# Attention's output product in three fp32r passes at the head of a slot's projections, and keys always projected into the second transpose bank

**Profiler page.** The page is one execution under the profiler, slowest core; times in us unless marked ns, Lnnn a source line. Parts: engine busy times, 40 slices in busy tenths (PEclk is TensorE's granted clock), DMA queues, the critical chain, the costliest instruction groups (busy, mean ns, idle before and its releaser), DMA issues.

```text
span 1499.2 us, 28760 instructions
## 1 busy us (share of the span) xinstructions
PE 1440.7 (96%) x9664; PEld 961.8 (64%) x9664; DVE 1080.2 (72%) x2413; ACT 811.6 (54%) x1912; POOL 292.7 (20%) x589
## 2 busy tenths in 40 slices
PE   1999999999988999999999999999899999999998
PEld 1666666666655666666666666666566666666665
DVE  5977877787666667676767676766577877787775
ACT  2443334333357777777777777777744334333432
POOL 2100000000013444443444434443400000000000
PEclk9999999999999999999999999999999999999999
DMA  5353333333310000000000000000033333333332
GB/s 183 120 169 111 102 112 107 111 105 111 108 43 1 2 2 2 2 2 1 2 2 2 2 2 2 2 2 2 1 97 112 113 115 107 115 115 113 112 117 84
DMA packets 58853, 97.77 MB, mean 65 GB/s; under 512 B 6145, under 2 KB 15361, under 8 KB 58753
## 3 DMA queue, kind: packets, MB, share of 16 engines
q1 hardware_dynamic: 58752, 96.44, 20.6%
HBM read 92.75 MB, written 3.67 MB: 64 GB/s over the span
## 4 chain that ended last, share of the span: by engine, by line
PE 88%; DVE 5%; ACT 4%; issue 1%; DMA 1%; SPq 0%; ACTq 0%; DVEq 0%
PE banks L374 19%; PE banks L196 14%; PE banks L198 12%; PE banks L197 12%; PE banks L503 9%; PE banks L468 9%; PE banks L489 5%; PE banks L516 3%; PE banks L478 2%; PE banks L336 2%; ACT work L777 2%; PE banks L346 1%; DVE work L1066 1%; DVE work L1094 1%; DVE q_lo L1139 1%
## 5 line engine op out<-in xcount | busy, mean ns | idle before, releaser
L722 ACT ACTIVATE work<-banks 128x512 f32<-128x512 f32 x336 | 200.5, 597 | 462.5 <-PE banks L198 443.4
L374 PE MATMUL banks<-work,wd 128*128 128x512 f32 x672 | 342.8, 593 | 0.3 <-DVE work L1094 0.3
L1066 DVE TENSOR_TENSOR work<-banks,work 128x512 f32<-128x512 f32 x336 | 231.7, 689 | 153.3 <-ACT work L722 148.3
L777 ACT ACTIVATE work<-banks,nmax 128x512 f32<-128x512 f32 (+3 forms) x512 | 263.7, 527 | 39.2 <-DVE nmax L1150 39.2
L1288 POOL TENSOR_SCALAR work<-work,rrec 128x512 f32<-128x512 f32 (+3 forms) x512 | 261.7, 533 | 0.0
L196 PE MATMUL banks<-xT_hi,wg_hi 128*128 (+1 forms) x336 | 247.8, 738 | 0.0
L1094 DVE TENSOR_TENSOR work<-work 128x512 f32<-128x512 f32 x320 | 225.6, 705 | 15.7 <-DVE work L1066 9.1
L1150 DVE TENSOR_REDUCE nmax<-banks 128x2 f32<-128x1024 f32 (+3 forms) x256 | 198.7, 817 | 11.4 <-PE banks L478 7.1
L1165 DVE COPY stage<-banks 128x1024 f32<-128x1024 f32 (+1 forms) x128 | 121.8, 952 | 66.9 <-PE banks L489 66.9
L374 PEld LDWEIGHTS banks<-work,wd 128*128 128x128 f32 x672 | 126.1, 189 | 33.8 <-DVE work L1094 2.3
L196 PE MATMUL banks<-xT_hi,wu_hi 128*128 (+1 forms) x336 | 133.2, 397 | 0.0
(11 more groups left out here) (122 smaller groups left out, 2198.7 us busy)
## 6 DMA issues: line engine op xcount, KB each, us to landing
work<-cw_rows SPq DMA_DIRECT2D x320, 256.0 KB, 3.1
x<-in_x SPq DMA_DIRECT2D x8, 256.0 KB, 7.6
out_rows<-x SPq DMA_DIRECT2D x8, 256.0 KB, 2.2
cw_rows<-cwT SPq DMA_DIRECT2D x16, 96.0 KB, 1.9
stage<-in_w_gate SPq DMA_DIRECT2D x3, 448.0 KB, 5.8
stage<-in_w_up SPq DMA_DIRECT2D x3, 448.0 KB, 6.4
wd<-in_w_down SPq DMA_DIRECT2D x3, 448.0 KB, 8.8
stage<-in_wq SPq DMA_DIRECT2D x1, 512.0 KB, 4.0
```

What stands on the lines that cost most here:

```text
L374: pe.matmul(psY, wd[:, j * P:(j + 1) * P], z[part_slot(j)], start=j == 0, stop=j == HT - 1, skip_group_check=True).then_inc(s["down_ps"], 1)
L722: nc.scalar.activation(silu[j % 2], psG[j % 3], ACT.Silu) \
L777: m = nc.scalar.activation(prob[:, p % 2, i, o:o + w], ps[:, i, so:so + w], ACT.Exp, bias=nmax[:, p % 2, i, qb:qb + 1], accum_out=rsum[:, ...
L1066: tt(gated[j % 3], psU[j % 3], silu[j % 2], ALU.mult) \
```

**Starting point.**

| | before |
|---|---|
| median of 3 runs | 1500.57 us |
| profiled execution, its own time | 1501.53 us |
| span of its profile | 1499.2 us |
| granted TensorE clock, mean | 0.994 |
| TensorE busy (PE) | 1440.7 us, 96% |
| VectorE busy (DVE) | 1080.2 us, 72% |
| ScalarE busy (ACT) | 811.6 us, 54% |
| GpSimd busy (POOL) | 292.7 us, 20% |
| 437 to 1052 us, about the attention stage: PE, DVE, ACT, POOL busy | 601.67, 421.85, 471.00, 256.38 of 615.00 us |
| high part of keys or queries, ScalarE (L755), mean, 437 to 1052 us | 601 ns |
| remainder of queries, VectorE (L1139), mean of 64 | 691 ns |

**Reference program.**

```python
x = x + 0.5 * ffn(layernorm(x))
x = x + attn(layernorm(x))     # attn(h) returns h + softmax(causal(q k^T / 8)) v @ Wo
x = x + 0.5 * ffn(layernorm(x))

def attn(x):                   # 16 heads of 64 columns, S = 512
    q, k, v = ((x @ w).reshape(B, S, 16, 64) for w in (Wq, Wk, Wv))
    scores = einsum('bqhd,bkhd->bhqk', q / 8, k) + causal_mask
    out = einsum('bhqk,bkhd->bqhd', softmax(scores), v).reshape(B, S, 1024)
    return x + out @ Wo
```

**Patch.** The output product becomes three fp32r passes: its weights are split into high and low parts with the other attention weights (ScalarE and GpSimd, late in the first feed-forward), and the context is taken out of PSUM as a high part (ScalarE) and a remainder (VectorE, a new instruction in each slot, behind the copy of the second transpose group). In a slot's order on TensorE the output product now comes first, then keys, values, queries; before, it was keys, values, output product, queries. Keys always go to `psT[:, 1]`, so the queries no longer wait for the keys' remainder; the first transpose group of the slot waits for it instead. The constants of the score mask move from the first transfer into one of their own, issued later.

```diff
-SMALL = 7 * P + E + TB * G * G
+SMALL = P + E + TB * G * G
...
-        attn_w = stage_flat[:, 0:3 * H * DK].rearrange("p (w c) -> p w c", w=3)
+        attn_w = stage_flat[:, 0:4 * H * DK].rearrange("p (w c) -> p w c", w=4)
-        aw = [sb(f"aw_{n}", [P, 3, H * DK], F32R) for n in ("hi", "lo")]
-        wo = sb("wo", [P, H * DK])
+        aw = [sb(f"aw_{n}", [P, 4, H * DK], F32R) for n in ("hi", "lo")]
...
+        half_f32 = work[:, 5 * CH:5 * CH + 6 * P]
...
-        ctx_sum = sb("ctx_sum", [P, CH])
+        ctx_parts = [sb(f"ctx_{n}", [P, CH], F32R) for n in ("hi", "lo")]
...
+        def part_source(which, early):
+            return psT[:, 1 - which, :] if early else psT[:, 1, :] if which else psA
...
-            sp.dma_start(small[:, :], small_in).then_inc(s["consts_loaded"], 16)
+            sp.dma_start(small[:, :], small_in[:, 0:SMALL]).then_inc(s["consts_loaded"], 16)
             load_x(sp, 0)
             sp.dma_start(gate_w[:, :], gate_in).then_inc(s["consts_loaded"], 16)
             sp.dma_start(bias[:, :], bias_in.partition_broadcast(P)).then_inc(s["consts_loaded"], 16)
+            sp.dma_start(half_f32, small_in[:, SMALL:]).then_inc(s["half_loaded"], 16)
...
             def project_out(b, p, first):
                 n = pair(b, p)
-                pe.wait_ge(s["ctx_sb"], n + 1)
+                pe.wait_ge(s["ctx_lo"], n + 1)
...
-                pe.matmul(psO, wo[:, p * P:(p + 1) * P], ctx_sum[:, :], start=p == 0, stop=p == HP - 1,
-                          skip_group_check=True).then_inc(s["out_ps"], 1)
+                c = slice(p * P, (p + 1) * P)
+                mm3(pe, psO, [w[:, 3, c] for w in aw], [t[:, :] for t in ctx_parts], p == 0, p == HP - 1) \
+                    .then_inc(s["out_ps"], 1)
...
-                    if have_q and special:
+                    if have_q:
                         pe.wait_ge(s["k_lo"], n + 3)
...
-                if have_q and not special:
+                if not (first and p < 2):
+                    bo, po = ahead(b, p, -2)
+                    project_out(bo, po, first)
+                if have_q:
+                    if first and p == 0:
+                        pe.wait_ge(s["q_lo"], 2)
+                    else:
+                        pe.wait_ge(s["pT_act"], 2 * n)
                     if p2 == 0:
                         pe.wait_ge(s["a_xT_lo"], b2 + 1)
-                    project(b2, p2, 1, psA)
-
+                    project(b2, p2, 1, psT[:, 1, :])
                 if have_v:
...
                     project_values((parity + (p >= 5)) % 2, (p + 3) % HP, psT[:, 0, :])
                 if have_q and special:
-                    if not have_v:
-                        pe.wait_ge(s["pT_act"], 2 * n)
-                    project(b2, p2, 1, psT[:, 1, :])
-                if not (first and p < 2):
-                    bo, po = ahead(b, p, -2)
-                    project_out(bo, po, first)
-                if have_q and special:
...
                 elif have_q:
-                    pe.wait_ge(s["k_lo"], n + 3)
+                    sums_out()
                 if have_q:
                     project(b2, p2, 0, psA)
...
             def ctx_copy(b, p, early):
...
-                nc.scalar.activation(ctx_sum[:, :], psA, ACT.Copy).then_inc(s["ctx_sb"], 1)
+                nc.scalar.activation(ctx_parts[0][:, :], psA, ACT.Copy).then_inc(s["ctx_hi"], 1)
...
-                if have_q and not special:
+                if have_q:
                     part_hi(*ahead(b, p, 2), 1, False)
                 if have_s:
                     exp(*ahead(b, p, 1), 0, first and p == 0)
                 if have_v:
                     value_copy(*ahead(b, p, 3), first and p < 5, psT[:, 0, :])
-                if have_q and special:
-                    part_hi(*ahead(b, p, 2), 1, False, True)
...
+            def ctx_low(b, p):
+                n = pair(b, p)
+                dve.wait_ge(s["ctx_hi"], n + 1)
+                tt(ctx_parts[1][:, :], psA, f32(ctx_parts[0][:, :]), ALU.subtract).then_inc(s["ctx_lo"], 1)
...
                     pT_copy(*ahead(b, p, -1), 1, first and p < 3)
+                if not (first and p < 2):
+                    ctx_low(*ahead(b, p, -2))
                 row_rec(b, p)
...
-            for w in range(3):
+            for w in range(4):
                 pool.wait_ge(s["aw_hi"], w + 1)
```

More of the change, by code:

```diff
@@ L64, in constants @@
     tie = np.broadcast_to((np.arange(G)[None, :] < np.arange(G)[:, None]), (P, TB, G, G))
-    small = np.concatenate([ident, *halves, iota, tie.reshape(P, -1)], 1)
+    small = np.concatenate([ident, iota, tie.reshape(P, -1), *halves], 1)
     return small.astype(np.float32)
@@ L90, in build @@
         ident = small[:, 0:P]
-        iota = small[:, 7 * P:7 * P + E]
-        tie = small[:, 7 * P + E:].rearrange("p (t a b) -> p t a b", t=TB, a=G)
+        iota = small[:, P:P + E]
+        tie = small[:, P + E:].rearrange("p (t a b) -> p t a b", t=TB, a=G)
         half = sb("half", [P, 6 * P], BF16)
@@ L168, in build @@
         psT, psA, psO = pairs[2], bank[6], bank[7]
-        names = """consts_loaded attn_w_loaded
+        names = """consts_loaded half_loaded attn_w_loaded
             stat_dve stat_act stat_rows stat_bn
@@ L178, in build @@
             q_ps k_ps v_ps q_hi q_lo k_hi k_lo v_sb s_ps max_done exp_done rec_done norm_done
-            pT_ps pT_act pT_dve ctx_ps ctx_sb out_ps outT_sb outT_ps out_added stored""".split()
+            pT_ps pT_act pT_dve ctx_ps ctx_hi ctx_lo out_ps outT_sb outT_ps out_added stored""".split()
         s = {n: sem("s_" + n) for n in names}
@@ L318, in _ @@
                 sp.dma_start(attn_w[:, w, :], src).then_inc(s["attn_w_loaded"], 16)
-            sp.dma_start(wo[:, :].rearrange("p (j d) -> p j d", d=P),
+            sp.dma_start(attn_w[:, 3, :].rearrange("p (j d) -> p j d", d=P),
                          wo_in.rearrange("(j p) d -> p j d", p=P)).then_inc(s["attn_w_loaded"], 16)
@@ L423, in ffn @@
                     pe.wait_ge(s["a_xT_lo"], 1)
-                    pe.wait_ge(s["aw_lo"], 3)
+                    pe.wait_ge(s["aw_lo"], 4)
                     pe.wait_ge(s["gated_done"], tiles(NC - 1, HT - 1))
@@ L563, in attn_slot, with sums_out @@
                     probT(*ahead(b, p, -1), 2)
[L566 to L571, removed]
+                def sums_out():
+                    if first and p == 0:
+                        pe.wait_ge(s["v_sb"], 3)
+                    elif first and p == 1:
+                        pe.wait_ge(s["q_lo"], 3)
+                    else:
+                        pe.wait_ge(s["ctx_lo"], n - 1)
+                if special:
+                    sums_out()
                 if p == 4 and not last:
@@ L622, in attn_slot @@
                     else:
-                        pe.wait_ge(s["ctx_sb"], n - 1)
+                        pe.wait_ge(s["ctx_lo"], n - 1)
                     attend(*ahead(b, p, -1))
@@ L714, in ffn_chunk @@
                         row_std(3)
-                    if std_n == 3 and j >= AW_SLOT and j - AW_SLOT < 3:
+                    if std_n == 3 and j >= AW_SLOT and j - AW_SLOT < 4:
                         attn_split_hi(j - AW_SLOT)
@@ L747, in a_xT_high, with part_hi @@
                     .then_inc(s["a_xT_hi"], 1)
-            def part_hi(b, p, which, early, special=False):
+            def part_hi(b, p, which, early):
                 n = pair(b, p)
@@ L754, in part_hi @@
                     act.wait_ge(s["s_ps"], 3 * n - 3)
-                nc.scalar.activation(qk[which][0][:, p % 2, :], psT[:, 1 - which, :] if early else psT[:, 1, :] if special else psA,
+                nc.scalar.activation(qk[which][0][:, p % 2, :], part_source(which, early),
                                      ACT.Copy, scale=(float(DK) ** -0.5, 1.0)[which]) \
@@ L805, in attn_slot @@
                 have_v = not (last and p >= 5)
-                special = p == 4 or (p == 5 and last)
                 if not (first and p < 2):
@@ L1130, in a_xT_low, with part_lo @@
                     .then_inc(s["a_xT_lo"], 1)
-            def part_lo(b, p, which, early, special=False):
+            def part_lo(b, p, which, early):
                 n = pair(b, p)
@@ L1136, in part_lo @@
                 hi, lo = [t[:, p % 2, :] for t in qk[which]]
-                ps = psT[:, 1 - which, :] if early else psT[:, 1, :] if special else psA
+                ps = part_source(which, early)
                 if which == 0:
@@ L1190, in attn_slot @@
                 if have_q:
-                    part_lo(*ahead(b, p, 2), 1, False, p == 4 or (p == 5 and last))
+                    part_lo(*ahead(b, p, 2), 1, False)
                 if p == 2 and not first:
@@ L1232, in attention @@
                 pT_copy(NC - 1, HP - 1, 1, False)
+                ctx_low(NC - 1, HP - 2)
                 for k in list(ROUTING)[6:]:
                     ROUTING[k](NC)
+                ctx_low(NC - 1, HP - 1)
                 add_out(NC - 1)
@@ L1243, in _ @@
```

(3 more changed lines are left out.)

**Effect.** New time over old: 1.027, so slower.

The changed kernel takes 1539.78 us (median of 4 runs, 1539.02 to 1540.53) against 1499.97 us before (median of 4 runs, 1496.93 to 1501.48): a ratio of 1.027, 95% interval 1.0254 to 1.0286. It is slower by 40 us.

The account below looks back on a forecast made before the run. TensorE was taken to bound the attention stage, its chain running matmul after matmul. From 1500.6 us, 34 us for late exponentials was added and 2 us for the start subtracted, giving 1532 us, range 1510 to 1544.

Parts of the forecast that it names:

- The main cause: Attention slot: with the output product ahead, keys end about 0.78 us later, delaying ScalarE's copy, exponentials and so the last scores.
- The step per slot: Ordinary attention slot: scores some 0.45 us late, queries' copy late by 0.78 us; taken as 0.55 us a slot.
- The sum over slots: Attention stage: 0.55 us a slot over 61 slots with exponentials, 34 us added.
- The gain of the passes: Output product on TensorE: three fp32r passes about 0.78 us against 0.82 for two fp32 passes, saving some 0.04 us a slot.
- The queries' wait: Queries on TensorE: their wait for the keys' remainder goes away, but shows no gap on TensorE.
- The prediction's way to a faster kernel: Attention slots: if exponentials have more slack, 0.12 us a slot and 2 us are saved, about 1491 us; faster 0.13.
- The remainder on VectorE: Each attention slot: the new subtraction, about 0.69 us, falls into VectorE's idle time behind the second transposes.
- The start: Kernel start: first constants shrink from 992 to 224 columns, ahead of the 6.97 us bias transfer; 2 us back.

**Why the prediction was right, and where its sum was off.**

**The main cause, as forecast.** The prediction said that moving the output product ahead of the keys delays the keys, with them their copy on ScalarE, and with that the first exponentials, which stand behind the copy in ScalarE's program order and whose bank the last score unit needs. That is what costs the time. In an ordinary slot of the changed kernel the exponentials end at 707.85 us and the scores start at 707.90, after 0.64 us without a matmul; between 480 and 1040 us such gaps add up to 33.5 us, where the kernel before has none, and over the whole span to 45.4 us against 3.9. With nothing changed but ScalarE's order, exponentials ahead of the keys' copy, the gaps went and the time fell from 1539.8 to 1493.3 us, under the 1499.6 of the kernel before on the same chip. With the output product back in fp32 and the remainder on VectorE gone, but the new order kept, the kernel took 1539.5 us, as long as the changed one: neither the passes nor the remainder make the loss.

ScalarE could have taken the exponentials earlier in the changed kernel too: it stood idle 1.05 us for the keys, until 705.91 us, and their row maxima had ended at 704.92. That it does not pick a later instruction that is ready agrees with the Trainium skill, "PSUM — Partial Sum Buffer", section "Engine vs sequencer instructions", which calls ScalarE's queue strict FIFO.

**The step per slot held.** The prediction took 0.55 us a slot, between 0.45 us by which the exponentials would be late and 0.78 us by which the queries' copy would be. An ordinary slot grew from 9.70 to 10.24 us, 0.54. Nearly all of it is the late exponentials: from the first product's start to the scores it is 3.74 us instead of 3.28, 0.46 more. The late queries add little: from the scores to the context product it is 1.70 us instead of 1.64. That 0.55 came out so close is in part luck, as it was a value picked between the two.

**The sum over slots was low.** 61 slots at 0.55 us gave 34 us; from the first to the last context product the stage grew by 40.5 us. A middle batch grew by 4.5 us, near 8 times 0.55, but unevenly: 0.76 and 0.81 us in two of the distances between context products, 0.23 in the one that holds the next batch's transposes. The first and the last batch make the rest: together 13.6 us, where two middle batches make 9. In them the same wait was longer, and a stretch at the lower level of TensorE's clock followed it, which the sum had no term for. In the first batch TensorE stood 2.06 us for the exponentials, the granted clock was 0.50 (1.2 GHz) soon after, from 478.5 to 481.9 us, and the context product there took 3.55 us instead of 2.37; the kernel before had 1.00 from 468 to 1040 us. In the last batch TensorE stood 2.68 us in one such place (1.70 before), and the granted clock was 0.50 from 1103.2 to 1106.6 us. The likeliest time of 1532 us was thus 8 us short, inside the range of 1510 to 1544.

**The gain of the passes was put too low.** The prediction valued three passes at 0.78 us against 0.82 for fp32, a gain of 0.04 us. Neither figure was the product's own. The 0.78 is the mean of keys and values, which holds the gap behind the transposes; a pass in a running chain starts 0.23 us after the one before, so three take 0.70. The 0.82 was the time until the queries could start, which is when the keys' remainder was ready: the remainder ended at 724.23 us and the queries started at 724.28. With the passes in the order of before, the queries started 0.82 us behind the output product all the same. In the slots where they wait for no remainder in either kernel, it was 1.65 us from the product's start to the scores with fp32 and 1.50 with three passes, a gain of 0.15 us. With the new order, product first, an ordinary slot is 0.09 us shorter with three passes than with fp32.

**The queries' wait was not free.** The prediction read no gap on TensorE from the queries' wait for the keys' remainder and gave its removal no worth in the sum. The modelled end of the fp32 product's records covered the wait; it shows as 30.6 us on the queries' weight loads between 480 and 1040 us. Taking it away is what lets the shorter product count: with the exponentials moved out of the way, product, keys, values and queries together took 3.04 us instead of 3.28, 0.24 us less. Of this the passes account for 0.15 as measured above, which leaves 0.09 for the wait. No run removed it alone, but the kernel before agrees: from the output product's start to the scores it took 1.72 us in an ordinary slot and 1.65 in a slot without the wait. The prediction's way to a faster kernel put passes and wait together at 0.12 us a slot and the time at 1491 us. With the exponentials moved it was 1493.3 us, but that the two are so close is luck: the gain in an ordinary slot was twice as large, and the remainder's losses, told next, took part of it back.

**The remainder on VectorE was not all in idle time.** It is 0.68 us a slot. In an ordinary slot with the order of before it cost nothing (9.70 us with and without it); but in that order it made one slot of a batch 0.49 us longer, and the last two distances between context products took 2.9 us more in each kernel that has it (9.54 and 7.85 us in the changed one, 8.98 and 5.48 with fp32 and no remainder). There TensorE waited 0.85 us for GpSimd, which had started later behind the remainder, and 1.39 us for the remainder itself, and the granted clock stayed at 0.50 for 6.8 us instead of 3.4, so that a context product took 3.73 us instead of 2.37. That the later waits kept the clock down is not shown by a run of its own.

**The start.** The prediction took 2 us back from the smaller first transfer. The bias transfer on the chain shrank from 6.97 to 3.55 us, and the changed kernel started attention's first product at 431.70 us instead of 433.79. The three other kernels with the same start had transfers of 4.79 to 5.53 us and began that product at 431.65, 432.90 and 433.65. In the last of these the first feed-forward gave nearly all of it back, so the 2 us are not shown as a gain of the whole.

**What to carry to other kernels.**

When work is put ahead of a producer on one engine, follow the consumer's queue on the other: an in-order engine that waits for the late result holds up everything behind it, and what it holds up may be what the first engine needs next. Move both orders together; here one swap in ScalarE's program turned a loss of 40 us into a gain of 6 (ratio 0.9967). A wait that shows no gap among the matmuls can still be the bound: compare the start with the moment at which what it needs is ready, and look at the weight loads. Shortening the work beside such a wait gains nothing alone; here three passes in place of fp32 left an ordinary slot at 9.70 us as long as the queries still waited.

**What the runs showed of the hardware that was not expected.**

One output product of 128x128 by 512 columns in fp32, two records 0.43 us apart in the trace, with the queries' three passes behind it, took 1.65 us from its start to the scores where nothing else was waited for; with the product in three fp32r passes, 0.23 us apart, it took 1.50. The three split passes were thus the shorter form by 0.15 us.

At a granted clock of 0.50 (1.2 GHz) for all or most of its length, a context product took 3.55 and 3.73 us, where it takes 2.37 at 1.00 (2.4 GHz). These stretches came behind gaps on TensorE of 2.06 and 2.37 us.
